# Turned token rows of the expert tiles in three buffers in place of two

**Profile.** How to read it: one execution, slowest core, us unless ns; L and a number is a source line. 1 busy time by engine, 2 the same in 40 slices (tenths; PEclk the granted TensorE clock), 3 DMA queues, 4 the chain that set the end, 5 groups by cost and what they waited for, 6 DMA issues and landing times.

```text
span 1607.6 us, 43463 instructions
## 1 busy us (share of the span) xinstructions
PE 1451.6 (90%) x17222; PEld 1090.2 (68%) x17222; DVE 1097.7 (68%) x1975; ACT 855.7 (53%) x1850; POOL 775.0 (48%) x689
## 2 busy tenths in 40 slices
PE   3788998999999999999998766999999999999987
PEld 2455665666666766666666555878888888888865
DVE  2786889888888888888888469774444444444457
ACT  1566876777778777777777322452323222222321
POOL 1575777767676767776776300003333333333210
PEclk9898999999999999999999678999999999999998
DMA  5577776777777776767784332643322222222182
GB/s 135 110 161 132 141 135 129 138 143 130 144 129 148 137 149 135 147 129 139 128 154 84 70 99 73 172 138 67 70 69 73 70 71 70 73 71 72 50 265 73
DMA packets 468338, 185.98 MB, mean 116 GB/s; under 512 B 418065, under 2 KB 456289, under 8 KB 468145
## 3 DMA queue, kind: packets, MB, share of 16 engines
q1 hardware_dynamic: 457392, 150.04, 47.2%
q0 software_dynamic: 10752, 33.17, 6.0%
HBM read 62.56 MB, written 18.35 MB: 50 GB/s over the span
## 4 chain that ended last, share of the span: by engine, by line
PE 56%; DVE 23%; ACT 11%; DMA 4%; issue 4%; SPq 2%; POOL 1%; DVEq 0%; POOLq 0%
PE ps L1013 23%; PE ps L1040 11%; PE ps L741 8%; DVE experts L1380 6%; ACT experts L1116 4%; DVE work L1511 4%; PE ps L733 4%; ACT experts L1103 3%; PE ps L758 2%; DVE experts L1468 2%; DMA experts<-experts 2%; PE ps L785 2%; PE ps L728 1%; DVE experts L1419 1%; PE ps L1045 1%
## 5 line engine op out<-in xcount | busy, mean ns | idle before, releaser
L1013 PE MATMUL ps<-work,experts 128*128 128x256 f16 x3564 | 408.3, 276 | 36.9 <-DVE work L1675 13.9
L1013 PEld LDWEIGHTS ps<-work,experts 128*128 (+1 forms) x3564 | 344.8, 99 | 91.3 <-DVE work L1675 14.7
L741 PE MATMUL ps<-experts 128*128 128x512 f16 (+2 forms) x2304 | 364.9, 310 | 30.9 <-DVE work L1524 14.5
L741 PEld LDWEIGHTS ps<-experts 128*128 128x128 f16 x2304 | 198.9, 100 | 174.1 <-DVE work L1524 28.7
L1103 ACT ACTIVATE work<-work 128x768 f16<-128x768 f32 (+1 forms) x140 | 104.4, 745 | 379.0 <-PE ps L1045 245.1
L1116 ACT ACTIVATE experts<-ps,experts 128x256 f32<-128x256 f32 x512 | 203.3, 473 | 74.9 <-DVE experts L1380 74.7
L687 POOL DMA_INDIRECT work<-token_in,work x76 | 73.8, 971 | 317.3 <-DMA work<-work 225.8
L620 POOL TENSOR_TENSOR experts<-experts 128x1024 f16<-128x1024 f32 x96 | 191.8, 1998 | 59.8 <-ACT experts L1103 59.8
L1040 PE MATMUL ps<-experts,work 128*128 (+1 forms) x1620 | 198.3, 276 | 3.7 <-DVE work L1688 3.7
L1040 PEld LDWEIGHTS ps<-experts,work 128*128 128x128 f16 x1620 | 155.5, 99 | 29.5 <-DVE work L1688 4.1
L1380 DVE TENSOR_REDUCE experts<-ps 128x4 f32<-128x1024 f32 x128 | 155.8, 1218 | 11.6 <-PE ps L758 10.5
(11 more groups left out here) (193 smaller groups left out, 2188.8 us busy)
## 6 DMA issues: line engine op xcount, KB each, us to landing
experts<-in_ctx SPq DMA_DIRECT2D x32, 512.0 KB, 5.0
experts<-choice_out POOLq DMA_DIRECT2D x8, 1024.0 KB, 13.1
experts<-in_x SPq DMA_DIRECT2D x32, 128.0 KB, 2.3
token_in<-experts SPq DMA_DIRECT2D x32, 128.0 KB, 2.8
work<-in_L_ffn_routed_gate SPq DMA_DIRECT2D x8, 352.0 KB, 3.1
experts<-experts SPq DMA_TRANSPOSE x160, 4.6
work<-in_L_ffn_routed_up SPq DMA_DIRECT2D x8, 320.0 KB, 4.2
out<-x_all POOLq DMA_DIRECT2D x5, 512.0 KB, 3.3
```

The source lines that it names most:

```text
L741: ins = pe.matmul(bank, lhs[a][k], rhs[b][k], start=(k == 0 and a + b == 0), stop=(last and k == len(lhs[0]) - 1 and a == 1))
L1013: ins = pe.matmul(out, experts_h[:, e, lo:lo + P], e_rows_t[k][:, b * DK + kk, :], start=(kk == 0 and a + b == 0), stop=(kk == DK - 1 and ...
```

**Starting point.**

| | before |
|---|---|
| median of three runs | 1606.47 us |
| profiled execution, its time | 1609.45 us |
| its span | 1607.6 us |
| TensorE (PE) busy | 1451.6 us (90%) |
| VectorE (DVE) busy | 1097.7 us (68%) |
| ScalarE (ACT) busy | 855.7 us (53%) |
| GpSimd (POOL) busy | 775.0 us (48%) |
| PE matmul line 1013 (gate and up), all | 408.3 us |
| PE waiting for DMA of turned rows after 1080 us | 7.7 us, once |
| DMA in the stretch 1530 to 1540 us | 408 GB/s |
| PE clock granted, 1080 to 1530 us / 1550 to 1560 us | 1.00 / 0.66 of full |

**Reference program.**

```python
def _expert(x, wg, wu, wd):
    return jax.nn.silu(x @ wg) * (x @ wu) @ wd
...
shared_out = _expert(x, shared_gate, shared_up, shared_down)
logits = x @ Wr * routing_bias
probs = jax.nn.sigmoid(logits)
scores, idx = jax.lax.top_k(probs, TOPK)          # 2 of 7 experts, hidden size 704
scores = scores / scores.sum(-1, keepdims=True)
...
for e in range(n_exp):
    combined = combined + _expert(xf, routed_gate[e], routed_up[e], routed_down[e]) * weights[:, e:e + 1]
return shared_out + combined.reshape(b, s, d)
```

**Patch.**

`e_rows_t` has `NROWS` = 3 buffers in place of 2, with one semaphore `rows_turned` each, and tile t uses buffer t % 3. The rows of tile t are asked for when the up products of tile t-3 are done. The rows of tiles 1 and 2 are both asked for ahead of the loop over the first tiles. The third buffer takes 512 words of each partition in the work area. To make room for its semaphore, `shared_hi` and `shared_lo` are dropped, and `kv_high` and `kv_split` count one step more in their place.

```diff
+NROWS = 3
...
-    e_rows_t = [place2(2 * DK * R // 2).bitcast(F16).rearrange("p (m n) -> p m n", n=R) for _ in range(2)]
+    e_rows_t = [place2(2 * DK * R // 2).bitcast(F16).rearrange("p (m n) -> p m n", n=R) for _ in range(NROWS)]
...
-    rows_turned = [sem(f"rows_turned{k}") for k in range(2)]
+    rows_turned = [sem(f"rows_turned{k}") for k in range(NROWS)]
...
-            wait(sp, S["up_done"], t * 2 - 2)
+            wait(sp, S["up_done"], 2 * (t - NROWS) + 2)
             apart(sp)
             for a in range(2):
-                sp.dma_start_transpose(e_rows_t[t % 2][:, :, a * P:(a + 1) * P], rows[a]).then_inc(rows_turned[t % 2], 16)
+                sp.dma_start_transpose(e_rows_t[t % NROWS][:, :, a * P:(a + 1) * P], rows[a]).then_inc(rows_turned[t % NROWS], 16)
...
-        turn_tokens(1, 1)
+        for t in range(1, NROWS):
+            turn_tokens(t, t)
         for t in range(FIRST):
...
-            if t + 2 < FIRST:
-                turn_tokens(t + 2, t + 2)
+            if t + NROWS < FIRST:
+                turn_tokens(t + NROWS, t + NROWS)
...
         def gather(t):
             if t > FIRST:
-                pool.wait_ge(rows_turned[(t - 1) % 2], ((t - 1) // 2 + 1) * 32)
+                pool.wait_ge(rows_turned[(t - 1) % NROWS], ((t - 1) // NROWS + 1) * 32)
...
-            wait(pe, rows_turned[t % 2], (t // 2 + 1) * 32)
+            wait(pe, rows_turned[t % NROWS], (t // NROWS + 1) * 32)
...
-        pe.wait_ge(S["shared_lo"], 1)
+        pe.wait_ge(S["kv_split"], 8)
...
-            tile(t, t % 2, 0, 0)
+            tile(t, t % NROWS, 0, 0)
```

More of the change, by code:

```diff
@@ L351, in program @@
         q_add_done q_bias_done q_cos_done q_heads_done q_loaded query_exp_done residual_done rope_q_done
-        route_exp route_mm route_step scores0_done scores1_done shared_hi shared_lo shared_loaded silu_ready
+        route_exp route_mm route_step scores0_done scores1_done   shared_loaded silu_ready
         slot_mm slots_loaded slots_read split_x2n_done start_loaded start_mm start_ready sum_decay_done
@@ L1091, in _ @@
             e = expert_of(t)
-            tile(t, t % 2, e, e_before)
+            tile(t, t % NROWS, e, e_before)
             e_before = e
-        tile(MID, MID % 2, 0, e_before)
+        tile(MID, MID % NROWS, 0, e_before)
         for t in range(MID + 1, NT):
-            tile(t, t % 2, 0, 0)
+            tile(t, t % NROWS, 0, 0)
         down(NT - 1, 0)
@@ L1313, in _ @@
                 nc.scalar.activation(experts_h[:, 0, 0:EW], shared_raw, ACT.Copy, scale=W_SCALE)\
-                    .then_inc(S["shared_hi"], 1)
+                    .then_inc(S["kv_high"], 1)
         act.wait_ge(S["route_step"], 1)
@@ L1659, in _ @@
             if s == SHARED_LOW:
-                dve.wait_ge(S["shared_hi"], 1)
+                dve.wait_ge(S["kv_high"], 3)
                 v.scalar_tensor_tensor(out=experts_h[:, 0, EW:], in0=shared_raw, scalar=W_SCALE,
                                        in1=experts_h[:, 0, 0:EW], op0=ALU.mult, op1=ALU.subtract)\
-                    .then_inc(S["shared_lo"], 1)
+                    .then_inc(S["kv_split"], 1)
         def hidden(t, half):
```

**Predicted.** TensorE was taken to set the expert part's pace at 11.3 us a tile, with VectorE taking over near the end. The sum was 1606.5 - 7.8 = 1598.7 us; predicted 1598.8 us, range 1596.5 to 1603.

**Outcome.** The edit saved 0.52% of the run time.

The changed kernel takes 1597.93 us in the median of 21 runs (1591.04 to 1603.76), the kernel before 1606.74 us in 21 runs (1601.89 to 1612.05). The ratio is 0.9948, with a 95% interval of 0.9935 to 0.9961: about 8.4 us faster, and between 6.3 and 10.4.

A forecast was written before the change was run, and what follows sets the result against it.

The forecast's parts named there:

- a wait of TensorE for one late set of token rows: Near the end of the expert part, fourth of the six last tiles: TensorE's 7.67 us wait for rows would be gone.
- Being ahead of the loads: Fourth of the last tiles: three buffers move its request to about 1524.8, ahead of the result loads issued from 1526.31 on.
- The loads as the reason for the slow transposes: Fourth of the last tiles: rows asked for behind the result loads land 17.63 us later, where about 3 us is normal.
- No gain elsewhere: Other gathered tiles: rows already land early, so a third buffer brings nothing; chunk loads at the expert part's start count nothing.
- The fifth tile's request, expected to meet the loads and still be early: Next tile's request meets the loads, lands at about 1555, and that tile isn't started before about 1560.
- The landing of about 35 us that would have ended slower: Next tile's request lands at 1572.6, costing 12.6 us against 7.8 won, giving 1611.3 us; chance of slower 0.03.
- Only 7.75 us of the removed wait come back: Last tiles: VectorE's 6.87 us combine, formerly under the wait, sets the pace; next combine starts at 1563.7, not 1571.45.
- The later rounds "follow unchanged": Rounds after that next combine, already paced by VectorE at 13.05 us, were to keep their length.

**Why the prediction was right, and where it was short.**

The forecast was 1598.8 us (its own sum gives 1598.7), and 1597.93 us was measured. The main cause is the one it named: a wait of TensorE for one late set of token rows is gone. With two buffers the turned rows for the fourth of the six last tiles were asked for 9.85 us behind the loads of the experts' results; they landed after 17.63 us, and TensorE waited 7.67 us for them. With three buffers they are asked for one tile earlier, 1.48 us ahead of the loads, and the wait is gone. With the three buffers kept but that single request made late again, the kernel took 1606.16 us (ratio 1.0003 to the kernel before); with that single request early and all others as late as before, it took 1596.67 us (0.9942).

**Being ahead of the loads: true of the changed kernel, but not what the gain needs.** In the kernel with only that request early, its two transposes were issued 1.1 and 2.7 us behind the first load and took 11.7 and 15.7 us to land. They had still landed 2.7 us before TensorE took up the tile, and the whole gain came. In the changed kernel with its combines cut to 8 of 256 columns, where the two go out just as far ahead of the first load as in the changed kernel itself, they landed after 2.6 and 6.2 us. Either does. What counted was the longer lead: TensorE was ready 10.0 us after the second transpose was issued in the kernel before, and 18.4 us after it in this one.

**The loads as the reason for the slow transposes: right.** With two buffers and seven of the eight loads held until the rows had landed, the same two transposes took 2.7 us in place of 17.6 us, and the kernel 1601.56 us (0.9963); it kept less of the gain since the held loads met the fifth tile's rows, and TensorE waited 3.45 us for those. In the stretch from 1530 to 1540 us of the kernel before, the DMA engines are busy all the time and move 408 GB/s. The Trainium skill, page "DMA: Bandwidth & Descriptors", section "Queues, rings and completion order", says that each DMA engine takes turns between the queues that have work for it, one packet at a time. The runs agree in that the transposes, on SyncE's queue, are slowed by loads on GpSimd's queue; whether the turns go by packets no run here shows.

**No gain elsewhere: right.** All other tiles get their rows one tile earlier too. From the first issue of a weight chunk to the first combine both kernels take 601.70 us (937.60 to 1539.30 before, 931.35 to 1533.05 after). That the two agree so closely is partly luck, as in all seven traces this stretch takes from 601.33 to 603.59 us; but the timed kernel with only the one early request has the whole gain (0.9942 against 0.9948).

**The fifth tile's request, expected to meet the loads and still be early: right.** It took 17.2 us and landed 5.6 us before TensorE took up its tile. The landing of about 35 us that would have ended slower did not come.

**Only 7.75 us of the removed wait come back, since VectorE's combine takes over: right, and shown.** The wait and the slowed matmuls behind it cost TensorE 7.67 + 1.65 = 9.32 us (36 matmuls in 5.74 us in place of 4.09). In the traces the distance between the two long combines shrank by 7.76 us, from 20.81 to 13.05 us, and VectorE's round of 13.05 us sets the pace from there. With the combines cut to 8 of 256 columns in both kernels, 9.52 us came back between the first and the last combine, where the wait and the slowed matmuls were 9.36 us.

**The later rounds "follow unchanged": short by 1.2 us in the traces.** They do up to the last combine. Behind it, the last down product took 1.16 us less: 6.79 us from the last combine to the last result before, 5.63 us after. The forecast had nothing for it. Its 34 matmuls are the same, and the clock granted to TensorE differs, 0.64 of full from 1597 to 1605 us before and 0.77 from 1583 to 1590 us after. With this term the traces give 7.76 + 1.16 = 8.92 us. The timed runs give 8.4 us, between 6.3 and 10.4, and can't tell whether the term belongs to the gain.

**What to carry to other kernels.**

Here a deeper buffer paid for the one request that met heavy traffic, and not for those that were early already. Look at when the longest landing was issued, what else was issued within a few microseconds of it, and whether one more buffer gives it a lead longer than the slow landing (here 18.4 us or more against 15.7 to 17.6) or moves it clear of the traffic. Then follow the collision to the next request in line and check that it has room. And before a removed wait is booked in full, look at what another engine did under it: here a combine of 6.87 us became the next limit and kept 1.6 us of 9.3. Traces of single executions are best compared between two marks in the program, here from the first combine to the last result, since the part ahead of the expert tiles scattered by 8.5 us. The choice of marks matters: the 600 us between the first weight chunk and the first combine still scattered by 2.3 us.

**What the runs showed that was not expected.**

Every last down product is the same 34 matmuls behind a wait of 3.3 to 3.7 us, yet the time from the last combine to the last result was 6.79 and 6.90 us in the two traces with the wait for the fourth tile's rows (the kernel before, and the changed kernel with that request late), 5.63 and 5.68 us in the two without it (the changed kernel, and the one with only that request early), 5.91 us with two buffers and the loads held, and 4.34 and 7.09 us with combines of 8 columns, with two and with three buffers. The granted clock in it runs from half of full (1.2 GHz) at the start of the 7.09 us to full (2.4 GHz) all through the 4.34 us. So this last stretch differs by up to 2.8 us between these kernels, a third of the gain under study. The Trainium skill, page "TensorE: Matmul & The Clock Gate", Part 1, section "What's actually happening", says that the moment at which the clock changes isn't tied to the kernel's own start. The spread over these traces goes with that, but the two pairs agree within 0.11 us, which would fit a lasting part as well. What sets the level in a given run was not tried and stays open, as does whether the 1.16 us are a lasting part of the gain.
